# Node network: weights split into 16-bit parts ahead of it, first and third layer as three 16-bit products, the third later on PE

## The chip, the core and the metric

The kernel runs on one NeuronCore of a Trainium2 chip. PE multiplies matrices, DVE and ACT work element by element, POOL does a few preparations, SP issues the loads and stores. The metric is the device time of one execution in microseconds; less is better.

## What is computed

Four graph layers on 3125 nodes with 256 features; the change is in the third (`_L2_gnn_ref`): a sum over edges (the aggregation), then on every node a network of three layers (the node network) with two normalisations inside:

```python
def _ln(x, g, b):
    m = jnp.mean(x, axis=-1, keepdims=True)
    v = jnp.var(x, axis=-1, keepdims=True)
    return (x - m) * jax.lax.rsqrt(v + LN_EPS) * g + b
...
e = jax.nn.relu(ea @ ee_w1 + ee_b1) @ ee_w2 + ee_b2
msg = x[src] + e
agg = jax.ops.segment_sum(msg, dst, num_segments=n)
h = (1.0 + eps) * x + agg
h = jax.nn.relu(_ln(h @ w1 + b1, g1, be1))
h = jax.nn.relu(_ln(h @ w2 + b2, g2, be2))
y = h @ w3 + b3
out = x + y
out = _ln(out, bn_g, bn_b)
return jax.nn.relu(out)
```

`w1` is 256x1024, `w2` 1024x1024, `w3` 1024x256. All is float32.

## The kernel before

The 3125 nodes are 25 blocks of 125, a block's nodes on the partitions. Each stage is one function with a program for each engine; the engines wait for one another only through semaphores that count, and each works its own program strictly in the order written. Between stages all engines meet.

`stage_aggregate` with `finish == "gin"` is the aggregation: per block PE multiplies a 125x3125 piece of the adjacency matrix (`a_ring`, five slots, loaded by SP four blocks ahead) with the node features (L627), ACT and DVE take the result apart and together (L662, L685), and DVE writes the network's input into `y` (L696). It goes over the blocks in five groups of five.

`stage_mlp` is the node network. Before the blocks, SP loads `w1`, the row vectors `b1`, `b2`, `b3`, `bn_g`, `bn_b` spread over 125 partitions, four column vectors (`m_cols`), then `w2` in eight pieces through four slots, then `w3` (L1296 to L1309). ACT and DVE split each piece of `w2` into a 16-bit high and low part (L1445, L1555). SP then loads 50 small pieces (`loops`), POOL changes them in two passes, and SP stores them back; nothing in the network waits for that.

Per block `b` the network does: DVE copies the input (`bring`, L1516), PE transposes it (`turn_input`, L1339), ACT copies the transposed input out (`head`, L1420), PE multiplies by `w1` in float32 (`first`, L1348: each float32 matmul is two passes in the trace). DVE adds the bias and forms statistics (`add_bias`, `factors`: L1497 to L1510, with a square root on ACT, `root`, L1424), ACT normalises (L1428), PE transposes (`turn`, L1355), ACT applies the rectifier twice, into `m_ut_hi` (16 bits) and `m_ut` (L1435, `turned`), DVE forms the low part (`low`, L1543). The second layer is three 16-bit products: high x high, high x low (`second_high`, L1364) and low x high (`second_low`, L1371), each for two halves `n` of 512 columns. Its result goes the same way through DVE, ACT and PE, and `third` (L1378) multiplies by `w3` in float32. `out` (L1520 to L1535) adds, normalises and writes the result.

The order on each engine is written out by hand in `part(b, begin, end)`, which mixes layer 1 of block `b + 1`, layer 2 of block `b` and layer 3 of block `b - 1`. On PE:

```python
turn(0, b); turn_input(b + 1)
second_high(b, 0); first(b + 1); second_low(b, 0)
turn(1, b - 1); third(b - 1)
second_high(b, 1); second_low(b, 1)
```

On DVE: second half of layer 2 of `b - 1`, its factors, `low(b)`, layer 1 of `b + 1` and its factors, `bring(b + 2)`, first half of layer 2 of `b`, `out(b - 1)`. On ACT: `turned` of layer 1 (high), root of layer 2, `head(b + 1)`, `turned` of layer 1 again, normalise and `turned` of layer 2 of `b - 1`, root and normalise of layer 1 of `b + 1`, root of `out`.

Of the kernel before, what the change touches and what calls it, by code (L numbers as in the profile page):

```python
# [12 lines left out]
F32 = mybir.dt.float32  # L13
# [16 lines left out]
GB = 5  # L30
# [528 lines left out]
def stage_aggregate(nc, k, name, ring, last_pass, parts, finish, w, bias, out_parts=None, rb1=None, eps=None):  # L559
# [6 lines left out]
    with ExitStack() as ctx:  # L566
# [18 lines left out]
        if gin:  # L585
            e_in = sb("e_in", [P, GB, D], F32)
            er = sb("er", [P, GB, D], F32)
            rb1row = sb("rb1", [P, D], F32)
            eps1 = sb("eps1", [P, 1], F32)
            s_e = [sem(f"e{i}") for i in range(GB)]  # L590
            s_er = sem("er")
            nw = 4
        with nc.Block() as block:
            @block.sync
            def _(sp):
# [5 lines left out]
                if gin:  # L601
                    for i in range(GB):
                        sp.dma_start(e_in[:, i, :], k.e_dram[i]).then_inc(s_e[i], 16)
                with sp.Fori(1, NG) as it:
                    for i in range(GB):
# [52 lines left out]
            def _(act):  # L658
                def step(s, i):
# [3 lines left out]
                    if at(s, 1):  # L663
# [3 lines left out]
                        act.copy(zt[:, slot(s, 1, i)], ps_t).then_inc(s_zt, 1)  # L667

                in_steps(act, step, 1)

            @block.vector
            def _(dve):
# [6 lines left out]
                def step(s, i, it=None):  # L679
# [7 lines left out]
                    if at(s, 2):  # L687
                        b = s - 2
                        dve.wait_ge(s_y, s - 1)
                        if gin:  # L690
# [6 lines left out]
                            dve.drain()  # L697
                            return
# [527 lines left out]
def stage_mlp(nc, k, w):  # L1226
# [8 lines left out]
    W2_SLOTS = 4  # L1235
    with ExitStack() as ctx:
        sb, sem = sb_of(nc, ctx), sem_of(nc, ctx)
        w1 = sb("m_w1", [128, 2, HID], F32)
        w2_in = sb("m_w2_in", [128, W2_SLOTS, HID], F32)
        w2_hi = sb("m_w2_hi", [128, KH, HID], F16)  # L1240
        w2_lo = sb("m_w2_lo", [128, KH, HID], F16)
# [9 lines left out]
        ut_hi = sb("m_ut_hi", [128, KH, P], F16)  # L1251
        ut_lo = sb("m_ut_lo", [128, KH, P], F16)
# [13 lines left out]
        s_uhi, s_ulo = sem("m_uhi"), sem("m_ulo")  # L1266
        s_win = [sem(f"m_win{n}") for n in range(W2_SLOTS)]
        s_w1, s_w3 = sem("m_w1"), sem("m_w3")
# [11 lines left out]
        with nc.Block() as block:  # L1280
# [14 lines left out]
            def _(sp):  # L1295
                sp.dma_start(w1[:], w["w1"].rearrange("(c p) n -> p c n", p=128)).then_inc(s_w1, 16)  # L1296
                w2_rows = w["w2"].rearrange("(c p) n -> p c n", p=128)
                for n, v in enumerate(("b1", "b2")):
                    sp.dma_start(rows[:, n, :], row_bcast(w[v], P, HID)).then_inc(s_w, 16)
                for n, v in enumerate(("b3", "bn_g", "bn_b")):  # L1300
                    sp.dma_start(rows3[:, n, :], row_bcast(w[v], P, D)).then_inc(s_w, 16)
                for n, v in enumerate(("g1", "be1", "g2", "be2")):
                    with nc.allow_non_contiguous_dma(reason="4 vectors of 1024"):
                        sp.dma_start(cols[:, n, :], w[v].rearrange("(c p) -> p c", p=128)).then_inc(s_w, 16)
                for c in range(KH):
                    if c >= W2_SLOTS:
                        sp.wait_ge(s_wlo, c - W2_SLOTS + 1)
                    sp.dma_start(w2_in[:, c % W2_SLOTS], w2_rows[:, c]).then_inc(s_win[c % W2_SLOTS], 16)
# [24 lines left out]
            def _(pe):  # L1333
                pe.wait_ge(s_w1, 16)

# [6 lines left out]
                def first(b, begin=False):  # L1342
# [3 lines left out]
                    for n in range(2):  # L1346
                        for c in range(2):
                            mm = pe.matmul(ps_m[0][:, n, :], ht[:, c, :], w1[:, c, n * 512:(n + 1) * 512],  # L1348
                                           start=(c == 0), stop=(c == 1))
# [9 lines left out]
                def second_high(b, n):  # L1359
                    for c in range(KH):  # L1360
                        if n == 0:
                            pe.wait_ge(s_uhi, b * KH + (c + 1))
                        for part_w in (w2_hi, w2_lo):
                            pe.matmul(ps_m[1][:, n, :], ut_hi[:, c, :], part_w[:, c, n * 512:(n + 1) * 512],  # L1364
                                      start=(c == 0 and part_w is w2_hi), stop=False, skip_group_check=True)

                def second_low(b, n):
                    for c in range(KH):
                        if n == 0 and c % 4 == 0:
                            pe.wait_ge(s_ulo, b * 2 + (c // 4 + 1))  # L1370
                        mm = pe.matmul(ps_m[1][:, n, :], ut_lo[:, c, :], w2_hi[:, c, n * 512:(n + 1) * 512],  # L1371
# [3 lines left out]
                def third(b):  # L1375
                    for c in range(KH):
                        pe.wait_ge(s_ut[1], b * KH + (c + 1))
                        mm = pe.matmul(ps_3, ut[:, 1, c, :], w3[:, c, :], start=(c == 0), stop=(c == KH - 1))  # L1378
                    mm.then_inc(s_mm[2], 1)

                def before():
                    turn_input(0)
                    first(0, begin=True)
                    pe.wait_ge(s_wlo, KH)
                    pe.wait_ge(s_w3, 16)

                def part(b, begin, end):
# [3 lines left out]
                    if not end:  # L1391
                        turn_input(b + 1)
# [22 lines left out]
            def _(act):  # L1415
                act.preload_act_table(ACT.Sqrt)

                def head(b):
                    act.wait_ge(s_tr0, b + 1)
                    act.copy(ht[:], ps_h).then_inc(s_ht, 1)  # L1420
# [18 lines left out]
                def before():  # L1439
# [3 lines left out]
                    for c in range(KH):  # L1443
                        act.wait_ge(s_win[c % W2_SLOTS], 16 * (c // W2_SLOTS + 1))
# [252 lines left out]
```

## Time and profile before

| what | us |
|---|---|
| three timed runs | 3533.75, 3530.82, 3532.80 |
| median | 3532.8 |
| span of the profiled execution | 3532.9 |
| PE busy in the span | 3059.7 (87%) |
| DVE busy | 2462.4 (70%) |
| ACT busy | 1369.0 (39%) |
| POOL busy | 81.2 (2%) |

The page gives no time for the profiled execution beside its span. Busy shares are means over stages with different limits. Times in the rows are us from the span's start. The aggregation of the third layer stands at about 1965 to 2139 us of the span, the node network at about 2139 to 2690.

### The profile page before, as it was taken

Reading aid. Unit: us, or ns where it says so; the run is one execution under the profiler, and the core shown is the slowest. Engines: PE = TensorE matmul, PEld = TensorE weight load, DVE = VectorE, ACT = ScalarE, POOL = GpSimd, SP = SyncE. Lnnn points to the kernel's source line nnn. Section 1 sums busy time; section 2 is a strip of 40 time slices with the busy share of each in tenths; the row PEclk is TensorE's granted clock in tenths of the full one; section 3 lists DMA queues with packets and bytes.
Section 4 is the critical chain, followed back from the end, with each engine's and each line's share of the span. In section 5 each row is a group of like instructions: output and inputs, shape, how many; then the busy total and the mean of one; then the engine's idle time right before and its main releaser. Section 6 shows DMA issues by size and latency. Waiting matters only on the chain. (4 is left out here: it accounts for less than half of the span.)

```text
span 3532.9 us, 69769 instructions
## 1 busy us (share of the span) xinstructions
PE 3059.7 (87%) x22966; PEld 2396.7 (68%) x22967; DVE 2462.4 (70%) x4800; ACT 1369.0 (39%) x2718; POOL 81.2 (2%) x91
## 2 busy tenths in 40 slices
PE   3999999999779999967888795999996789868885
PEld 3999989888746565646677463666664577747674
DVE  4999999999833232268997334665656799769995
ACT  1333333333310000125555113555554566635553
POOL 0000000001100000000000001000000000000000
PEclk9999999999989999988999897999998899979997
DMA  1112222323333333315321333100001533043411
GB/s 59 35 45 72 71 80 83 106 91 107 110 125 124 105 120 111 109 53 182 118 91 43 129 116 105 18 0 0 0 0 52 174 118 98 25 157 119 126 55 37
DMA packets 188096, 297.61 MB, mean 84 GB/s; under 512 B 27008, under 2 KB 166519, under 8 KB 188024
## 3 DMA queue, kind: packets, MB, share of 16 engines
q1 hardware_dynamic: 179624, 253.53, 23.2%
q0 software_dynamic: 8400, 43.21, 3.2%
q8 instruction: 35, 0.57, 0.1%
q14 instruction: 37, 0.30, 0.0%
HBM read 248.73 MB, written 47.96 MB: 84 GB/s over the span
## 5 line engine op out<-in xcount | busy, mean ns | idle before, releaser
L1213 PE MATMUL ps<-h_att,t_p 125*125 125x257 f32 x3750 | 860.9, 388 | 98.9 <-DVE t_p L1170 79.8
L1213 PEld LDWEIGHTS ps<-h_att,t_p 125*125 125x125 f32 x3750 | 691.1, 189 | 261.0 <-DVE t_p L1170 139.5
L445 PE MATMUL ps<-dst_hot,src_hot 125*128 125x125 f16 x11150 | 653.5, 218 | 0.9
L445 PEld LDWEIGHTS ps<-dst_hot,src_hot 125*128 125x128 f16 x11150 | 633.7, 97 | 15.8 <-DVE src_hot L335 12.8
L335 DVE TENSOR_SCALAR src_hot<-src_iota,src_f 125x3200 f16<-125x3200 f16 x446 | 466.6, 1046 | 0.0
L1067 ACT ACTIVATE t_e<-t_rrow,q 125x625 f32<-125x625 f32 x375 | 306.0, 816 | 346.1 <-DVE t_x L1158 339.1
L385 ACT ACTIVATE r_hi<-ps 125x512 f16<-125x512 f32 x223 | 134.7, 604 | 532.3 <-PE ps L427 532.3
L1170 DVE SCALAR_TENSOR_TENSOR t_p<-t_x,t_counts 125x625 f32<-125x625 f32 x375 | 302.0, 805 | 37.5 <-PE ps L1213 26.2
L1158 DVE TENSOR_TENSOR t_x<-t_e 125x625 f32<-125x625 f32 x375 | 301.1, 803 | 37.7 <-ACT t_e L1069 33.6
L627 PE MATMUL ps<-parts_a,a_ring 125*125 125x512 f16 x1250 | 282.4, 383 | 48.7 <-DMA g_bias<-in_L_gnn_b 48.7
L1069 ACT ACTIVATE t_e<-t_rrow,q_slope 125x625 f32<-125x625 f32 x375 | 300.6, 802 | 0.0
L627 PEld LDWEIGHTS ps<-parts_a,a_ring 125*125 125x125 f16 x1250 | 172.2, 138 | 148.2 <-DMA g_bias<-in_L_gnn_b 49.4
L685 DVE TENSOR_TENSOR g_z<-ps,g_z_lo 125x256 f32<-125x256 f32 x75 | 31.8, 425 | 335.1 <-ACT g_z_lo L662 335.1
L1096 DVE SCALAR_TENSOR_TENSOR m_qmax<-m_masks,q,m_qmax 125x625 f32<-125x625 bf16 x288 | 249.3, 866 | 2.7
L662 ACT ACTIVATE g_z_lo<-ps 125x256 f32<-125x256 f32 x75 | 28.8, 384 | 479.9 <-PE ps L629 479.9
L1435 ACT ACTIVATE m_ut<-ps,m_cols 128x125 f32<-128x125 f32 x400 | 145.6, 497 | 69.0 <-PE ps L1355 69.0
L627 PE MATMUL ps<-parts_c,a_ring 125*125 125x512 f16 x625 | 141.0, 383 | 33.5 <-DMA gi_eps<-in_L_gnn_eps 33.5
L1364 PE MATMUL ps<-m_w_hi,m_ut_hi 128*125 128x512 f16 x400 | 153.9, 385 | 0.4 <-ACT m_ut_hi L1435 0.3
L338 DVE SCALAR_TENSOR_TENSOR r_lo<-ps,r_hi 125x512 f16<-125x512 f32 x223 | 153.8, 690 | 0.2 <-ACT r_hi L385 0.2
L1364 PE MATMUL ps<-m_w_lo,m_ut_hi 128*125 128x512 f16 x400 | 152.6, 382 | 0.0
L425 PE MATMUL ps<-w_hi_e,f_hilo 128*125 128x256 f16 x448 | 111.9, 274 | 45.1 <-DVE f_hilo L316 45.1
L627 PE MATMUL ps<-parts_b,a_ring 125*125 125x512 f16 x625 | 141.2, 383 | 6.0 <-DMA g_bias<-in_L_gnn_b 6.0
(219 smaller groups left out, 3874.1 us busy)
## 6 DMA issues: line engine op xcount, KB each, us to landing
a_ring<-a_dram SPq DMA_DIRECT2D x100, 781.2 KB, 4.3
m_masks<-m_dram SPq DMA_DIRECT2D x75, 781.2 KB, 6.2
t_counts<-a_dram SPq DMA_DIRECT2D x75, 781.2 KB, 4.5
ea<-in_eaT SPq DMA_DIRECT2D x224, 125.0 KB, 2.1
a_dram<-a_out POOLq DMA_DIRECT2D x25, 781.2 KB, 4.6
m_dram<-m_out POOLq DMA_DIRECT2D x25, 781.2 KB, 3.8
m_w_in<-in_L_gnn_w SPq DMA_DIRECT2D x8, 512.0 KB, 5.0
xs<-in_x SPq DMA_DIRECT2D x1, 3125.0 KB
```

The costliest lines, as they stand in the source:

```text
L335: dve.tensor_scalar(src_hot[:, i], k.src_iota[0:P], src_f[:, bass.ds(j * 2 + i, 1)], None, ALU.is_equal).then_inc(s_hot, 1)
L338: dve.scalar_tensor_tensor(r_lo[:], mlp[:], 0.0, r_hi[:, :, 0:D], ALU.max, ALU.subtract).then_inc(s_rlo, 1)
L445: mm = pe.matmul(chunk(c), src_hot[:, i, c, :], dst_hot[:, i, :], start=False, stop=False, skip_group_check=True)
L627: pe.matmul(k.ps[0:P, bank, :], a_ring[0:P, i, c * P:(c + 1) * P], parts[:, c, :], start=(c == 0), stop=False)
L1067: act.activation(e[:, m, 0, :], rrow[:, 0].rearrange("p j n -> p (j n)"), ACT.Exp, bias=k.q[:, c:c + 1])
L1069: act.activation(e[:, m, 1, :], rrow[:, 1].rearrange("p j n -> p (j n)"), ACT.Exp, bias=k.q_slope[:, c:c + 1]).then_inc(s_e, 1)
L1096: dve.scalar_tensor_tensor(qmax[:], chunk(masks, c), k.q[:, c:c + 1], qmax[:], ALU.add, ALU.max).then_inc(s_max, 1)
L1158: dve.tensor_tensor(x[:, c % 2].rearrange("p j n -> p (j n)"), e[:, m, 0, :], e[:, m, 1, :], ALU.max).then_inc(s_x, 1)
L1170: dve.scalar_tensor_tensor(p[:, p_slot(c)], x[:, c % 2], 1.0, chunk(counts, c), ALU.min, ALU.mult).then_inc(s_p, 1)
L1213: mm = pe.matmul(k.ps[0:P, j, 0:D + 1], p[:, p_slot(c), j, :], k.h[:, c, :], start=(c == 0), stop=(c == NB - 1))
L1364: pe.matmul(ps_m[1][:, n, :], ut_hi[:, c, :], part_w[:, c, n * 512:(n + 1) * 512], start=(c == 0 and part_w is w2_hi), stop=False, skip_gr ...
L1435: act.activation(ut_hi[:, c, :] if high else ut[:, l, c, :], ps_u[:, c // 4, c % 4, :], ACT.Relu, bias=cols[:, 2 * l + 1, c:c + 1], scale= ...
```

## The change

A new class `MlpWeights` holds the 16-bit parts of `w1` and `w2`, the column vectors and a row maximum `ymax`; it is created ahead of the aggregation. During the aggregation SP loads `w1` and `w2` in ten pieces into two staging slots, ACT forms the high and DVE the low part of one piece in two of five blocks, and DVE takes the largest magnitude of each row of `y`. In the network the input is scaled by it, its high part is ACT's copy and its low part a subtraction on DVE (`low_input`); `first` and `third` are three 16-bit products each. DVE splits the third layer's input (`third_parts`). `third` moves on PE behind `second_high(b, 1)`. `w3` is split at the network's start.

```diff
 stage_aggregate, sync:
+                    for q in range(2):
+                        sp.dma_start(staged[:, q], mw.w1[:, q]).then_inc(mw.s_in[q], 16)
+                    for n, v in enumerate(mw.vectors):
+                            sp.dma_start(mw.cols[:, n, :], v).then_inc(mw.s_cols, 16)
...
+                        if gin and i >= 3:
+                            q = i - 3
+                            sp.wait_ge(mw.s_lo, it * 2 + (q - 1))
+                            sp.dma_start(staged[:, q], mw.w2[:, bass.ds(it * 2 + (q - 2), 1)].rearrange("p a n -> p (a n)")
+                                         ).then_inc(mw.s_in[q], 16)
 scalar, after block i of a group:
+                    if gin and it is not None and i in (1, 3):
+                        act.wait_ge(mw.s_in[q], it * 16 + 16)
+                        act.mul(blk(mw.hi, it * 2 + q), staged[:, q], mw.SCALE).then_inc(mw.s_hi, 1)
 vector:
+                            dve.tensor_reduce(col(mw.ymax, b), blk(k.y, b), AX.X, ALU.max, apply_absolute_value=True)
...
+                def low_weights(i, it=0):
+                    dve.wait_ge(mw.s_hi, it * 2 + (q + 1))
+                    dve.scalar_tensor_tensor(blk(mw.lo, it * 2 + q), staged[:, q], mw.SCALE, blk(mw.hi, it * 2 + q), ALU.mult,
+                                             ALU.subtract).then_inc(mw.s_lo, 1)
 stage_mlp, tensor:
-                            mm = pe.matmul(ps_m[0][:, n, :], ht[:, c, :], w1[:, c, n * 512:(n + 1) * 512],
-                                           start=(c == 0), stop=(c == 1))
+                            for part_w in (w1_hi, w1_lo):
+                                pe.matmul(ps_m[0][:, n, :], ht_hi[:, c, :], part_w[:, c, half],
+                                          start=(c == 0 and part_w is w1_hi), stop=False, skip_group_check=True)
+                        if n == 0:
+                            pe.wait_ge(s_htlo, b + 1)
+                        for c in range(2):
+                            mm = pe.matmul(ps_m[0][:, n, :], ht_lo[:, c, :], w1_hi[:, c, half], start=False, stop=(c == 1),
...
-                        pe.wait_ge(s_ut[1], b * KH + (c + 1))
-                        mm = pe.matmul(ps_3, ut[:, 1, c, :], w3[:, c, :], start=(c == 0), stop=(c == KH - 1))
+                        if c % 4 == 0:
+                            pe.wait_ge(s_ulo3, b * 2 + (c // 4 + 1))
+                        for part_w in (w3_hi, w3_lo):
+                            pe.matmul(ps_3, ut_hi[:, 1, c, :], part_w[:, c, :], start=(c == 0 and part_w is w3_hi), stop=False,
+                        mm = pe.matmul(ps_3, ut_lo[:, 1, c, :], w3_hi[:, c, :], start=False, stop=(c == KH - 1),
...
                         turn(1, b - 1)
+                        pe.wait_ge(s_read[1], b * 2)
+                    second_high(b, 1)
+                    if not begin:
...
                         third(b - 1)
-                        pe.wait_ge(s_read[1], b * 2)
-                    second_high(b, 1)
                     second_low(b, 1)
 scalar:
+                    act.wait_ge(s_w3, 16)
+                    act.mul(w3_hi[:], w3[:], WS).then_inc(s_whi, 1)
 vector:
+                def low_input(b):
+                    dve.wait_ge(s_ht, b + 1)
+                    dve.tensor_tensor(ht_lo[:], ps_h, ht_hi[:], ALU.subtract).then_inc(s_htlo, 1)
...
+                def third_parts(b):
+                    if not isinstance(b, int) or b >= 1:
+                        dve.wait_ge(s_mm[2], b)
+                    for m in range(2):
+                        half = slice(m * 4, (m + 1) * 4)
+                        dve.wait_ge(s_ut[1], b * KH + 4 * (m + 1))
+                        dve.tensor_scalar(ut_hi[:, 1, half], ut[:, 1, half], 1.0, None, ALU.mult)
+                        dve.drain()
+                        dve.tensor_tensor(ut_lo[:, 1, half], ut[:, 1, half], ut_hi[:, 1, half],
+                                          ALU.subtract).then_inc(s_ulo3, 1)
...
+                    if not end:
+                        low_input(b + 1)
                     low(b)
                     if not end:
                         add_bias(0, b + 1, (0, 1))
                         factors(0, b + 1)
                         if not isinstance(b, int) or b + 2 < NB:
                             bring(b + 2)
+                    if not begin:
+                        third_parts(b - 1)
                     add_bias(1, b, (0,), begin=begin)
```

Three places show how the instructions move. The first is PE, in the loop over blocks, from the low products of the second layer's first half on (`m_un` is the normalised row, `m_w` with `m_ut` the third layer, `m_w_hi` and `m_w_lo` the second weight's parts). Before:

```order
L1371 MATMUL ps<-m_w_hi,m_ut_lo 125x512 x4
L1355 MATMUL ps<-ident,m_un 128x125 x8
L1377 REGISTER_ALU
L1378 MATMUL ps<-m_w,m_ut 125x256
...
L1364 MATMUL ps<-m_w_hi,m_ut_hi 125x512
L1364 MATMUL ps<-m_w_lo,m_ut_hi 125x512
```

With the change (`mw_hi`, `mw_lo` are now the second weight's parts, `m_w_hi` and `m_w_lo` the third's):

```order
L1422 MATMUL ps<-mw_hi,m_ut_lo 125x512 x8
L1406 MATMUL ps<-ident,m_un 128x125 x8
L1415 MATMUL ps<-mw_hi,m_ut_hi 125x512
L1415 MATMUL ps<-mw_lo,m_ut_hi 125x512
...
L1431 MATMUL ps<-m_w_hi,m_ut_hi 125x256
L1431 MATMUL ps<-m_w_lo,m_ut_hi 125x256
L1433 MATMUL ps<-m_w_hi,m_ut_lo 125x256
```

The third layer, eight products before and 24 now, has gone from ahead of the 16 high products to behind them, and only the eight low products of the half follow it.

The second place is DVE in the same loop, from the reciprocal of the first layer's factors (`m_rs`) to the first step of `out` (`m_r`). Before:

```order
L1484 RECIPROCAL m_rs<-m_rs 125x1
L1510 SCALAR_TENSOR_TENSOR m_rs<-m_mv,m_rs 125x1
L1516 ISA
L1516 TENSOR_SCALAR m_hin<-y 125x256
L1493 ISA
L1497 SCALAR_TENSOR_TENSOR m_u<-ps,m_rows 125x512
L1504 BN_STATS m_st<-m_u 125x6
L1520 TENSOR_TENSOR m_r<-ps,m_rows 125x256
```

With the change:

```order
L1543 RECIPROCAL m_rs<-m_rs 125x1
L1569 SCALAR_TENSOR_TENSOR m_rs<-m_mv,m_rs 125x1
L1575 ISA
L1575 TENSOR_SCALAR m_hin<-y,m_scale_in 125x256
L1617 ISA
L1618 TENSOR_SCALAR m_ut_hi<-m_ut 128x500
L1620 TENSOR_TENSOR m_ut_lo<-m_ut,m_ut_hi 128x500
...
L1556 SCALAR_TENSOR_TENSOR m_u<-ps,m_rows 125x512
L1563 BN_STATS m_st<-m_u 125x6
L1584 SCALAR_TENSOR_TENSOR m_r<-ps,m_rows 125x256
```

The two pairs of the third layer's parts stand between the copy of the input block and the first half of the second layer.

The third place is SP at the network's start. Before:

```order
L1296 DMA m_w<-in_L_gnn_w 128x2x1024
L1299 DMA m_rows<-in_L_gnn_b 125x1024 x2
L1301 DMA m_rows<-in_L_gnn_b 125x256
L1301 DMA m_rows<-in_L_gnn_bn_g 125x256
L1301 DMA m_rows<-in_L_gnn_bn_b 125x256
...
L1308 DMA m_w_in<-in_L_gnn_w 128x1024 x8
L1309 DMA m_w<-in_L_gnn_w 128x8x256
L1311 DMA loops<-a_dram 125x125
```

With the change:

```order
L1351 DMA m_rows<-in_L_gnn_b 125x1024
L1352 DMA m_rows<-in_L_gnn_b 125x1024
L1354 DMA m_rows<-in_L_gnn_b 125x256
L1354 DMA m_rows<-in_L_gnn_bn_g 125x256
L1354 DMA m_rows<-in_L_gnn_bn_b 125x256
L1355 DMA m_w<-in_L_gnn_w 128x8x256
L1357 DMA loops<-a_dram 125x125
```

The first and the second weight and the column vectors are no longer loaded here; the third weight and the loops follow directly on the row vectors.

## Rows read from the trace of the kernel before

**Rows 1.** Stretches: length; busy PE, PEld, DVE, ACT, POOL; clock; DMA share; GB/s.
```profile
2140.00:2182.00 42.00, 10.20 (x24) 5.55 (x25) 13.01 (x17) 13.03 (x20) 0.04 (x1) 0.58 0.64 195
2302.00:2402.00 100.00, 99.39 (x462) 65.87 (x460) 61.05 (x148) 59.34 (x155) 0.00 (x0) 1.00 0.00 0
```

**Rows 2.** Timeline of one block, PE: start, length, engine, line, operation, [idle before].
```profile
2404.47 3.60 PE L1348 MATMUL ps<-m_w,m_ht 128*125 128x512 f32 x8
...
2407.90 1.89 PE L1371 MATMUL ps<-m_w_hi,m_ut_lo 128*125 128x512 f16 x8
...
2409.63 1.02 PE L1355 MATMUL ps<-ident,m_un 125*128 125x125 f32 x8
...
2410.77 3.72 PE L1378 MATMUL ps<-m_w,m_ut 128*125 128x256 f32 x16
...
2419.51 1.02 PE L1355 MATMUL ps<-ident,m_un 125*128 125x125 f32 x8
```

**Rows 3.** Timeline of the same block, DVE.
```profile
2401.00 0.69 DVE L1497 SCALAR_TENSOR_TENSOR m_u<-ps,m_rows 125x512 f32<-125x512 f32 x1 [0.42 <-issue]
...
2402.84 0.15 DVE L1482 TENSOR_SCALAR m_rs<-m_mv 125x1 f32<-125x1 f32 x1
...
2413.27 0.16 DVE L1484 RECIPROCAL m_rs<-m_rs 125x1 f32<-125x1 f32 x1 [1.96 <-ACT m_rs L1424]
...
2413.65 0.29 DVE L1516 TENSOR_SCALAR m_hin<-y 125x256 f32 x1
...
2415.24 0.41 DVE L1520 TENSOR_TENSOR m_r<-ps,m_rows 125x256 f32<-125x256 f32 x1
...
2415.84 0.42 DVE L1522 TENSOR_TENSOR m_r<-m_r,xs 125x256 f32<-125x256 f32 x1 [0.18 <-issue]
...
2416.33 0.43 DVE L1524 BATCH_NORM_STATS2 m_st<-m_r 125x6 f32<-125x256 f32 x1
...
2420.69 0.69 DVE L1497 SCALAR_TENSOR_TENSOR m_u<-ps,m_rows 125x512 f32<-125x512 f32 x1 [0.42 <-issue]
```

**Rows 4.** Timeline of the same block, ACT.
```profile
2403.28 0.41 ACT L1420 COPY m_ht<-ps 128x250 f32<-128x250 f32 x1
...
2410.26 2.88 ACT L1435 ACTIVATE m_ut<-ps,m_cols 128x125 f32<-128x125 f32 x8 [2.66 <-PE ps L1355]
```

**Rows 5.** Prices: timeline of PE elsewhere; DVE group (mean ns); a tile's durations.
```profile
304.08 0.27 PE L425 MATMUL ps<-w_hi_e,f_hilo 128*125 128x256 f16 x1
304.19 0.27 PE L427 MATMUL ps<-w_low_e,f_low 97*125 97x256 f16 x1
...
L126 DVE CAST pairs<-pairs_i 100x500 f32<-100x500 int32 x1 | 0.4, 422 | 2.7 <-DMA pairs_i<-in_dst 2.7
...
L1543 DVE TENSOR_TENSOR m_ut_lo<-m_ut,m_ut_hi x50: 665/680/6101, 2184.0 to 2662.4; 128x500 f16<-128x500 f32 x50
```

**Rows 6.** Timeline of the network's start.
```profile
2158.31 0.17 DVE L1549 TENSOR_SCALAR m_cols<-m_cols 128x16 f32<-128x16 f32 x1 [18.57 <-DMA m_cols<-in_L_gnn_be]
...
2162.21 1.24 ACT L1428 ACTIVATE m_un<-m_u,m_rs 125x1024 f32<-125x1024 f32 x1 [0.47 <-DVE m_rs L1510]
...
2163.36 3.88 ACT L1445 ACTIVATE m_w_hi<-m_w_in 128x1024 f16<-128x1024 f32 x4
...
2178.27 1.54 PEld L1355 LDWEIGHTS ps<-ident,m_un 125*128 125x128 f32 x8 [27.66 <-DVE m_w_lo L1555]
...
2179.47 2.88 ACT L1435 ACTIVATE m_ut_hi<-ps,m_cols 128x125 f16<-128x125 f32 x8 [3.23 <-PE ps L1355]
```

**Rows 7.** Three more stretches, columns as in the first group.
```profile
2145.00:2146.00 1.00, 0.54 (x2) 0.38 (x2) 0.00 (x0) 0.37 (x1) 0.00 (x0) 0.50 0.30 123
2208.00:2212.00 4.00, 2.12 (x6) 1.34 (x7) 3.91 (x4) 0.00 (x0) 1.29 (x1) 0.50 0.17 33
2804.00:2808.00 4.00, 3.23 (x16) 2.48 (x15) 3.90 (x6) 2.32 (x4) 0.00 (x0) 1.00 0.93 292
```

**Rows 8.** DVE group of the aggregation: busy us, mean ns, idle before.
```profile
L685 DVE TENSOR_TENSOR gi_z<-ps,gi_z_lo 125x256 f32<-125x256 f32 x25 | 10.6, 425 | 102.7 <-ACT gi_z_lo L662 102.7
```

More of the change, by code:

```diff
@@ L556, in load, with __init__, stage_aggregate @@
         sp.dma_start(self.tile[:, i, :], src).then_inc(self.loaded[i], 16)
-def stage_aggregate(nc, k, name, ring, last_pass, parts, finish, w, bias, out_parts=None, rb1=None, eps=None):
+class MlpWeights:
+    SCALE = 64.0
+    MANY = 2 + HID // 128
+    def __init__(self, nc, ctx, w):
+        sb, sem = sb_of(nc, ctx), sem_of(nc, ctx)
+        self.w1 = w["w1"].rearrange("(c p) n -> p c n", p=128)
+        self.w2 = w["w2"].rearrange("(c p) n -> p c n", p=128)
+        self.vectors = [w[v].rearrange("(c p) -> p c", p=128) for v in ("g1", "be1", "g2", "be2")]
+        self.hi = sb("mw_hi", [128, self.MANY, HID], F16)
+        self.lo = sb("mw_lo", [128, self.MANY, HID], F16)
+        self.cols = sb("mw_cols", [128, 4, HID // 128], F32)
+        self.ymax = sb("mw_ymax", [P, NB], F32)
+        self.s_in = [sem("mw_in0"), sem("mw_in1")]
+        self.s_hi, self.s_lo, self.s_cols = sem("mw_hi"), sem("mw_lo"), sem("mw_cols")
+def stage_aggregate(nc, k, name, ring, last_pass, parts, finish, w, bias, out_parts=None, rb1=None, eps=None, mw=None):
     gin = finish == "gin"
@@ L658, in _, with step @@
             def _(act):
-                def step(s, i):
+                def step(s, i, it=0):
                     if at(s, 0):
@@ L667, in step @@
                         act.copy(zt[:, slot(s, 1, i)], ps_t).then_inc(s_zt, 1)
-                in_steps(act, step, 1)
+                    if gin and it is not None and i in (1, 3):
+                        q = i // 2
+                        act.wait_ge(mw.s_in[q], it * 16 + 16)
+                        act.mul(blk(mw.hi, it * 2 + q), staged[:, q], mw.SCALE).then_inc(mw.s_hi, 1)
+                for i in range(GB):
+                    step(i, i)
+                with act.Fori(1, NG) as it:
+                    for i in range(GB):
+                        step(it * GB + i, i, it)
+                step(NB, 0, None)
             @block.vector
@@ L717, in _ @@
                         step(it * GB + i, i, it)
+                        if gin and i in (1, 3):
+                            low_weights(i, it)
                 for i in range(2):
@@ L1265, in stage_mlp @@
         s_ut = [sem("m_ut1"), sem("m_ut2")]
-        s_uhi, s_ulo = sem("m_uhi"), sem("m_ulo")
-        s_win = [sem(f"m_win{n}") for n in range(W2_SLOTS)]
-        s_w1, s_w3 = sem("m_w1"), sem("m_w3")
+        s_uhi, s_ulo, s_ulo3 = sem("m_uhi"), sem("m_ulo"), sem("m_ulo3")
+        s_w1, s_w3, s_htlo = sem("m_w1"), sem("m_w3"), sem("m_htlo")
         s_whi, s_wlo, s_cols = sem("m_whi"), sem("m_wlo"), sem("m_cols")
@@ L1295, in _ @@
             def _(sp):
[L1296 to L1299, printed above, removed]
+                sp.dma_start(rows[:, 0, :], row_bcast(w["b1"], P, HID)).then_inc(s_w1, 16)
+                sp.dma_start(rows[:, 1, :], row_bcast(w["b2"], P, HID)).then_inc(s_w, 16)
                 for n, v in enumerate(("b3", "bn_g", "bn_b")):
                     sp.dma_start(rows3[:, n, :], row_bcast(w[v], P, D)).then_inc(s_w, 16)
[L1302 to L1308, printed above, removed]
                 sp.dma_start(w3[:], w["w3"].rearrange("(c p) n -> p c n", p=128)).then_inc(s_w3, 16)
@@ L1434, in turned @@
                             act.wait_ge(s_tr[l], b * 2 + (c // 4 + 1))
-                        act.activation(ut_hi[:, c, :] if high else ut[:, l, c, :], ps_u[:, c // 4, c % 4, :], ACT.Relu,
+                        act.activation(ut_hi[:, 0, c, :] if high else ut[:, l, c, :], ps_u[:, c // 4, c % 4, :], ACT.Relu,
                                        bias=cols[:, 2 * l + 1, c:c + 1],
@@ L1574, in _ @@
                 factors(1, NB - 1)
+                third_parts(NB - 1)
                 out(NB - 1)
@@ L1646, in program @@
         k.y = sb("y", [P, NB, D], F32)
+        mid = ExitStack()
+        w = {v: ins["L2_gnn_" + v] for v in (
+            "w1", "w2", "w3", "b1", "b2", "b3", "g1", "be1", "g2", "be2", "bn_g", "bn_b")}
+        mw = MlpWeights(nc, mid, w)
         with ExitStack() as gin:
@@ L1651, in program @@
             stage_aggregate(nc, k, "gi", ring, True, pa, "gin", ins["L2_gnn_ee_w2"], ins["L2_gnn_ee_b2"],
-                            rb1=ins["L2_gnn_ee_b1"], eps=ins["L2_gnn_eps"])
-        stage_mlp(nc, k, {v: ins["L2_gnn_" + v] for v in (
-            "w1", "w2", "w3", "b1", "b2", "b3", "g1", "be1", "g2", "be2", "bn_g", "bn_b")})
+                            rb1=ins["L2_gnn_ee_b1"], eps=ins["L2_gnn_eps"], mw=mw)
+        stage_mlp(nc, k, w, mw)
+        mid.close()
         recycle(nc)
```

82 lines of the change are left out of this document (51 added, 31 removed).

## The prediction

> **What bounds the kernel now.** I read three views, from the whole to one block. The stretches come first [rows 1]: from 2140 to 2182 us, the start of the node network, PE is busy 10.20 of 42 us, while from 2302 to 2402 it is busy 99.39 of 100 us at a granted clock of 1.00. So the network has a slow start and then blocks that PE bounds.
>
> The timeline of one of these blocks, PE's rows [rows 2], shows what fills them. I count from the block's start, the transposes of the first layer; those of the next block begin at 2419.51. DVE's first row of a block repeats after 2420.69 - 2401.00 = 19.69 us [rows 3], so this block began at 2399.82. First layer of the next block: 2404.47 to 2407.90, 3.43 us for 8 float32 passes of 512 columns. Eight low products of the second layer: 2407.90 to 2409.63, 1.73 us, 0.216 each. Then transposes (1.14 with a short wait), then from 2410.77 to 2419.51 8.74 us: the third layer and 24 products of 0.216 (5.18), which leaves 3.56 for the third layer.
>
> DVE [rows 3] is to be read as a chain: half of the second layer of the block before (2401.00) with its statistics (2402.84), much waiting, the reciprocal (2413.27, 1.96 us after the wait for ACT began), the copy of an input block (2413.65), and the output chain, 2415.24 to the next block's 2420.69: 5.45 us with the loop's branch. Today this chain starts some 15.4 us into a block and ends 1.2 us after the next one has begun, which nobody waits for. ACT [rows 4] copies the input at 2403.28 and turns the second layer from 2410.26.
>
> **The change, part by part.** *PE's products.* A 16-bit product of 256 columns follows the one before after 0.11 us (304.08, 304.19 [rows 5]; same shape, weights changing each time). First layer: 12 x 0.216 = 2.59 for 3.43. Third: 24 x 0.11 = 2.64 for 3.56. If PE stayed the bound, a block would be 4.64 + 2.59 + 1.73 + 1.14 + 2.64 + 5.18 = 17.92 us, 1.77 less than now.
>
> *DVE's new work.* Per block: the low part of the input (250 columns), and for each half of the third layer's input a rounding to 16 bits and a subtraction, both of 500 columns. The subtraction has its twin, 0.68 [rows 5]. The rounding has none here; I take 0.42, the conversion of 100x500 [rows 5], which also goes from a 4-byte type with no second tensor. Its ends: 0.29 (the copy of 256 columns [rows 3]) and 0.68. Between them lies a wait for the result before: 2415.84 + 0.42 to 2416.33, a gap of 0.07 [rows 3]. So a half costs 0.42 + 0.08 + 0.68 = 1.18, and new work is some 2.8 us beside DVE's 61.05 of 100 us, or 12.0 a block [rows 1]. It fits 17.9 us by sum. It does not fit by order. The Trainium skill ("VectorE: DVE Perf Modes", The DRAIN you can't avoid) says that after each DVE operation a flush of about its duration less 266 ns keeps the next one out; by it this half would cost some 0.5 us more. The gap of 0.07 after an operation of 0.42 speaks against it, and the sum goes by the row.
>
> *The new loop of waits.* On DVE the new parts stand behind the factors and the copy, which wait for ACT's root, and that comes behind all eight turned pieces. In a block without any lag PE would finish its high products at 4.64 + 2.59 + 1.73 + 0.86 + 3.45 = 13.3 us and then wait for the first half. The copy before it ends today at 2413.94, 14.1 us in, with the first layer's gain at 13.3 to 13.4; with 1.2 for the half PE stalls 1.3 us. Then the third layer ends only 1.73 us before the block, so the output chain starts some 4 us later than now and pushes the next block's first DVE step to about 4 us after its start. ACT's root waits for that step, ACT's input copy stands behind the root, PE's first layer behind the copy. So a closed loop, around which everything waits:
> - third layer's end to the output chain 0.3 (today's wait of DVE for PE after a last product, an estimate), output chain and branch 5.45 [rows 3];
> - half a layer and its statistics, 2401.00 to 2402.99: 1.99 [rows 3]; root, copy (0.41) and hand-over 0.58 [rows 4];
> - first layer 2.59, low products 1.73 [rows 2];
> - transposes to ACT, 2409.63 to 2410.26: 0.63; the turned pieces and the root, 2410.26 to 2413.27: 3.01; reciprocal to copy 0.38; copy 0.30 [rows 2 to 4];
> - first half of the parts 1.18, hand-over 0.05; third layer 2.64.
>
> Sum 20.83, 1.14 more than now. With the ends of the rounding's price 20.7 to 21.1. The 22 spacings from block 2 to block 24 give +25.1 us (+22 to +31).
>
> *The start.* Today PE waits 27.66 us for the last low part of the second weight (2178.27), and ACT turns the first piece at 2179.47 [rows 6]. The network began about 2139.5 (DVE's row at 2158.31 was idle for 18.57, behind its first copy). Now it begins 0.5 later (a reduction is added to the last step before). DVE forms scales and copies the input, PE transposes it, ACT copies it, and the first layer runs without waiting for its weight: some 1.5 + 0.7 + 0.5 us (estimates, the steady rows at half clock) and 12 x 0.43 = 5.2, together 8 us, to 2148. From there to the normalised rows it is 2158.31 to 2162.21 + 1.24, 5.1 us, so 2153. But ACT scales the third weight before it turns anything: 2048 columns at 3.88/4 = 0.97 per 1024 [rows 6] is 1.94 us. That weight is loaded behind five row vectors, 1.375 MB. While these run now, 30% of the DMA engines are busy and 123 GB/s move [rows 7]: 11.2 us. If the third weight's share on those engines comes behind them (0.33 MB, 2.7 us), it lands at 2140 + 1.5 + 11.2 + 2.7 = 2155.4, and ACT turns at 2157.4: **22 us saved**. If it doesn't, the first layer sets the time, ACT turns at 2155 and 24.5 are saved; I take 22, since a third of the engines is what the row shows. The Trainium skill ("DMA: Bandwidth & Descriptors", Why a DMA increments its semaphore by 16 and not by 1) says that a transfer runs on the largest number up to 16 that divides its outer dimensions, 5 for 125 partitions, and that each engine takes descriptors in ring order. With it the landing is the later one, and 30% of 16 engines agrees with five.
>
> *Block 0 and 1.* Block 0 saves 0.84 in the first layer and has no third; block 1 has no lag at its start but the stall: -0.4 together. POOL's two passes over the loops move forward with the loads that they wait for, and meet block 1 as they do now.
>
> *The end.* The last output chains come 3.4 us later behind the late third layer, the parts stand alone before the last third layer (2.5), and the last block starts with the lag (1.3): +7.
>
> *The aggregation.* 14 transfers on SP, ten scalings of 0.97 on ACT, ten low parts and 25 reductions on DVE. PE waits for none: DVE is idle 102.7 / 25 = 4.1 us per block before its first step [rows 8], and 0.43, in two of five blocks some 1.2 more, goes into that. The four vectors of single elements hold SP some 9 us before the first ring load (now they do so in the network's start); the ring's five slots are full then. If this cover were gone, ten pairs would cost 2.2 us each: +22.
>
> Sum: -22 - 0.4 + 25.1 + 7 = +9.7. The profiled span is 3532.9 us and the median of the three runs 3532.8, so nothing is to be scaled: **3543 us**.
>
> **The rivals.**
> - *The loop doesn't close, PE stays the bound* (the other side: faster). It decides by whether the first half of the parts is there when the high products end, 13.3 us into the block. For it: DVE's busy sum, 14.8 of 17.9. Against it: the reciprocal behind ACT's root, which DVE must have first, comes 13.4 us into the block today. Then 23 spacings save 1.77 each, 22 come from the start, 2.5 are lost at the end: 3473. Chance 0.09.
> - *The stall comes, but the lag is not carried on*: a block is 13.3 + 1.3 + 2.64 + 1.73 = 19.0, 22 spacings save 0.7, total 3532.9 - 22 - 0.4 - 15.4 + 7 = 3502. It needs DVE to catch up 4 us a block, which I don't see. 0.06.
> - *The clock falls in the stalls.* After PE's idle 4.6 us around 2207 the clock was 0.50, the lower level of 1.2 GHz; in 2804 to 2808, with 0.77 of 4 us idle, it stayed at 1.00 [rows 7]. The new stalls, about 1.9 and 1.3 us, lie between. If the low products ran at half clock, 22 x 1.73 = 38 more: 3581. 0.05.
> - *The aggregation pays for the split*: +22, 3565. 0.04.
> - *Each DVE step keeps the next one out for its duration less 0.27 us*: 0.15 and 0.41 more around the loop, 22 x 0.56 = 12, 3555. The gap of 0.07 is against it. 0.02. (The Trainium skill's section on the drain, named above, has it so.)
> - My forecast: 0.74.
>
> **How the numbers follow.** A measurement of this kernel can tell about 0.2%, 7 us, from no change. My case lies between 3530 and 3556 by the bounds of the rounding (-3 to +6), the start (-2.5 to +2) and the end (some 4 either way): 0.03 of its 0.74 below 3526, 0.25 within 7 us, 0.46 above. Faster: 0.09 + 0.06 + 0.03 = 0.18. Same: 0.25. Slower: 0.46 + 0.05 + 0.04 + 0.02 = 0.57. The range takes in my case, the second rival and half of the fourth: 3502 to 3562; it leaves out 0.09, 0.05 and 0.02.
>
> **What the profile will show.** Right: the first turned piece at about 2157; blocks 20.8 us apart with PE busy some 85%, waiting for ACT's input copy at the first layer (1.7) and for DVE's parts at the third (1.3); the output chain starting after the third layer and crossing the block's border. Wrong: blocks under 19.7 us, a clock below 1.00 in them, or a first turned piece after 2165.

## The result, and the profile after

The changed kernel takes 3549.02 us (median of four runs, 3548.12 to 3550.29), the kernel before 3531.81 beside it: 1.0049 times as long, 95% interval 1.0035 to 1.0064, or +17.2 us. The forecast was 3543 (+10), range 3502 to 3562.

Two stretches of the profile after, columns as in [rows 1], show gain and loss. At the start of the network PE works 28.12 us where it had 10.20. In the blocks it works 86.82 of 100 us where it had 99.39, at an unchanged granted clock of 1.00.

```profile
2140.00:2182.00 42.00, 28.12 (x117) 17.25 (x115) 20.16 (x30) 17.86 (x41) 8.07 (x2) 0.78 0.36 88
2302.00:2402.00 100.00, 86.82 (x483) 59.16 (x481) 68.62 (x161) 56.77 (x147) 0.00 (x0) 1.00 0.00 0
```

The timeline of one block after, in the form of [rows 2 to 4], engine by engine; [rows 2] shows no wait of PE. PE, with its two large new waits in brackets (a third, for ACT's turned pieces, is 0.27 us):

```profile
2415.63 0.43 PE L1394 MATMUL ps<-mw_hi,m_ht_hi 128*125 128x512 f16 x1 [1.50 <-ACT m_ht_hi L1480]
...
2418.28 1.94 PE L1422 MATMUL ps<-mw_hi,m_ut_lo 128*125 128x512 f16 x8
2420.05 1.02 PE L1406 MATMUL ps<-ident,m_un 125*128 125x125 f32 x8
...
2425.60 0.32 PE L1431 MATMUL ps<-m_w_hi,m_ut_hi 128*125 128x256 f16 x1 [1.08 <-DVE m_ut_lo L1620]
...
2428.27 1.89 PE L1422 MATMUL ps<-mw_hi,m_ut_lo 128*125 128x512 f16 x8
```

DVE, from the start of one output chain (L1584) to the next:

```profile
2407.44 0.42 DVE L1584 SCALAR_TENSOR_TENSOR m_r<-ps,m_rows 125x256 f32<-125x256 f32 x1 [0.45 <-PE ps L1433]
...
2412.06 0.43 DVE L1600 BATCH_NORM_STATS2 stats<-xs  x1 [0.17 <-issue]
2413.04 0.69 DVE L1556 SCALAR_TENSOR_TENSOR m_u<-ps,m_rows 125x512 f32<-125x512 f32 x1 [0.55 <-issue]
2413.82 0.69 DVE L1563 BATCH_NORM_STATS2 m_st<-m_u 125x6 f32<-125x512 f32 x1
...
2414.87 0.15 DVE L1541 TENSOR_SCALAR m_rs<-m_mv 125x1 f32<-125x1 f32 x1
...
2423.68 0.16 DVE L1543 RECIPROCAL m_rs<-m_rs 125x1 f32<-125x1 f32 x1 [1.52 <-ACT m_rs L1484]
...
2424.11 0.35 DVE L1575 TENSOR_SCALAR m_hin<-y,m_scale_in 125x256 f32 x1
2424.38 0.41 DVE L1618 TENSOR_SCALAR m_ut_hi<-m_ut 128x500 f16<-128x500 f32 x1
2424.87 0.68 DVE L1620 TENSOR_TENSOR m_ut_lo<-m_ut,m_ut_hi 128x500 f16<-128x500 f32 x1
...
2428.47 0.42 DVE L1584 SCALAR_TENSOR_TENSOR m_r<-ps,m_rows 125x256 f32<-125x256 f32 x1 [0.46 <-PE ps L1433]
```

ACT, which hands DVE's lateness on to PE (the copy L1480 stands behind the root L1484) and turns the second layer for DVE (L1495):

```profile
2415.06 0.20 ACT L1484 ACTIVATE m_rs<-m_rs 125x1 f32<-125x1 f32 x1 [2.22 <-DVE m_rs L1541]
2415.21 0.37 ACT L1480 CAST m_ht_hi<-ps 128x250 f16<-128x250 f32 x1
...
2420.68 2.88 ACT L1495 ACTIVATE m_ut<-ps,mw_cols 128x125 f32<-128x125 f32 x8 [1.19 <-PE ps L1406]
```

Read in order of time, the rows close a ring: output chain and branch 2407.44 to 2413.04 (5.60); half a layer, root and copy, to PE at 2415.63 (2.59); first layer to 2418.28 (2.65); low products to 2420.05 (1.77); transposes to ACT at 2420.68 (0.63); turned pieces and root, to the reciprocal at 2423.68 (3.00); factors and copy to 2424.38 (0.70); the first half of the parts, to PE at 2425.60 (1.22); third layer to 2428.27 (2.67); next output chain at 2428.47 (0.20). The sum is 21.03 us, the distance from one L1584 to the next.

Where the 17 us went, each stretch from row to row of the two profiled executions:

| stretch | before | after | change | forecast |
|---|---|---|---|---|
| aggregation's first product to the network's first load | 174.32 | 174.64 | +0.3 | +0.5 |
| to ACT's first turned piece | 40.09 | 20.82 | -19.3 | -22.5 |
| to ACT's input copy in block 1 | 20.06 | 19.50 | -0.6 | -0.4, with the next row |
| to the copy in block 2 | 26.63 | 29.09 | +2.5 | |
| 20 blocks on (19.68 and 21.04 each) | 393.60 | 420.73 | +27.1 | +22.8 |
| to the network's last step on DVE | 69.78 | 77.46 | +7.7 | +9.3 |

The forecast column spreads the prediction's terms over these stretches: the start is its 22 and the 0.5 by which the network begins later, and two of its 22 spacings stand in the last row. The measured changes add up to +17.7. The spans differ by 13.8 only, as the profiled execution of before was late already when its aggregation began (1965.06 us, after 1960.77; in the ten runs below 1960.3 to 1963.8, one of them a variant of the kernel before at 1961.3), in code that the change does not touch. The runs' medians fit the sum.

### The profile page after: what moved, and what is told of

It reads as the page before. It is cut to its first block and busy times, and to the rows that moved or that the text cites. A ratio compares the mean times of both kernels' runs of the same rounds, so it can differ in the third digit from the quotient of the medians.

```text
span 3546.7 us, 70620 instructions
## 1 busy us (share of the span) xinstructions
PE 3026.2 (85%) x23266; PEld 2390.5 (67%) x23267; DVE 2539.5 (72%) x4957; ACT 1375.6 (39%) x2721; POOL 73.7 (2%) x91
## 5 line engine op out<-in xcount | busy, mean ns | idle before, releaser
L1415 PE MATMUL ps<-mw_hi,m_ut_hi 128*125 128x512 f16 x400 | 154.8, 387 | 12.2 <-ACT m_ut_hi L1495 12.0
L1495 ACT ACTIVATE m_ut<-ps,mw_cols 128x125 f32<-128x125 f32 x400 | 144.3, 474 | 38.4 <-PE ps L1406 38.4
L1415 PE MATMUL ps<-mw_lo,m_ut_hi 128*125 128x512 f16 x400 | 153.3, 383 | 0.0
```

Of the source, the lines that this page charges most:

```text
L1415: pe.matmul(ps_m[1][:, n, :], ut_hi[:, 0, c, :], part_w[:, c, n * 512:(n + 1) * 512], start=(c == 0 and part_w is w2_hi), stop=False, skip ...
L1495: act.activation(ut_hi[:, 0, c, :] if high else ut[:, l, c, :], ps_u[:, c // 4, c % 4, :], ACT.Relu, bias=cols[:, 2 * l + 1, c:c + 1], sca ...
```

## The experiments

Theories: **the closed loop** of the forecast sets the blocks' pace; or it doesn't, and the price lies in a single wait, in DVE's sum of work, or in the lateness of the third layer alone.

**The third layer put back** (e1):

```diff
+ third(b): ut[:, 1, c, :], w3[:, c, :], 8 float32 products, between turn(1, b - 1) and second_high(b, 1)
- third_parts(b - 1)
```

(Shortened: the scale of the output and ACT's wait for its buffer change with the call.)

> The changed kernel with the third layer alone put back: eight float32 products from m_ut at their old place on PE, no third_parts; the split in the aggregation, the 16-bit first layer and the scaled third weight's parts (now unused) stay. Closed loop (my theory): the loop ran through the late third layer and its parts, so it is gone and PE bounds a block again, at the old 19.68 us less what the first layer saves, 3.43 - 2.64 = 0.79: 18.9 us, against 21.04 in the changed kernel. 21 spacings x 2.14 = 45, and 6 to 7 us come back at the end: 3549 - 52 = 3497, faster than both. Rival A (the first layer's low input, which waits for DVE, is what holds PE): blocks stay above 20.5, total 3535 or more. Rival B (DVE has too much work in sum): DVE loses 2.2 us of 14.5 a block, period about 18.8 as well, but then a step of DVE costs its time wherever it stands, which the two runs with an added step tell.

Measured: 3492.25 us, 0.9888 of before (0.9873 to 0.9903), 57 less than the change; blocks 18.82 to 18.85 us apart; PE again full:

```profile
2302.00:2402.00 100.00, 99.28 (x501) 69.97 (x500) 66.31 (x159) 62.20 (x161) 0.00 (x0) 1.00 0.00 0
```

So the start and the 16-bit first layer together gain 40 us over the kernel before, and the third layer's part alone costs 57. Rival A is out, as the low input of the first layer is still there; rival B falls with e4 below, where one more step of DVE costs nothing.

**The third layer early, in 16 bits** (e2):

```diff
  turn(1, b - 1)
+ third(b - 1)
  second_high(b, 1)
- third(b - 1)
  second_low(b, 1)
```

> The changed kernel with the third layer, still three 16-bit products, at its old place on PE, ahead of the second half's high products. Closed loop: PE now waits for DVE's parts with 16 products (3.45 us) less in between, so the wait at the third layer grows from 1.1 to some 4.7 us, the wait for the input copy goes (the output chain starts earlier), block about 22.4 us: 3549 + 21 x 1.35 = 3577. Rival (the lateness of the third layer alone makes the lag, and early it would be gone): block at most 19.5, total about 3515.

Measured: 3615.12 us, 1.0233 of before (1.0217 to 1.0249); blocks 23.9 us apart. The rival is out: early is worse. The wait is as long as expected, but the block 1.5 us longer. One block's first product of the third layer, the first product behind that layer, and two stretches:

```profile
2415.06 0.47 PE L1431 MATMUL ps<-m_w_hi,m_ut_hi 128*125 128x256 f16 x1 [4.54 <-DVE m_ut_lo L1619]
...
2419.27 0.38 PE L1415 MATMUL ps<-mw_hi,m_ut_hi 128*125 128x512 f16 x1
```

```profile
2412.00:2415.00 3.00, 0.00 (x0) 0.00 (x0) 1.68 (x6) 2.35 (x5) 0.00 (x0) 0.97 0.00 0
2415.00:2418.00 3.00, 2.94 (x14) 2.94 (x15) 2.31 (x5) 0.00 (x0) 0.00 (x0) 0.50 0.00 0
```

After the stall the clock is 0.50, the lower level of 1.2 GHz, and the third layer takes from 2415.06 to 2419.27, 4.21 us, instead of 2.67. That is the missing 1.5 us a block.

**One more DVE step, in the loop or beside it** (e3, e4):

```diff
 e3, end of out(b):
+ dve.tensor_tensor(spare[:], blk(k.xs, b), blk(k.xs, b), ALU.add)
 e4, scales(0, b), ahead of the wait for the root:
+ dve.tensor_tensor(spare[:], blk(k.xs, NB - 1), blk(k.xs, NB - 1), ALU.add)
```

> The changed kernel with one more DVE step of 125x256 (two float32 inputs, 0.42 us, 0.5 with its gap) at the end of the output chain; its result is not used. Closed loop: it lies on the loop, so every block takes 0.5 us more, 21.54 us, 22 x 0.5 = +11: 3560. Rival (no loop, PE waits for something else, and DVE has 6 us of idle time a block): no change, 3549.

> The changed kernel with the same DVE step (125x256, two float32 inputs, 0.5 us with its gap) between the variance of the first layer and the wait for ACT's root, where DVE idles 1.5 us a block; its result is not used. Closed loop: not on the loop, the idle time takes it: block 21.04 us as in the changed kernel, 3549. Rival (DVE's sum of work sets the block): +0.5 a block, 3560, as where the step stands in the output chain.

Measured: e4 3548.71 us, blocks 21.04; e3 3577.15, 1.0126 of before (1.011 to 1.0141), so +28 and not +11. Beside the loop the step is free, so DVE's sum of work is not the bound. In the loop, 9 of the 20 steady blocks take 21.53 to 21.59 us, 0.5 more as expected, and the other 11 take 23.17 to 23.19. Two blocks of e3, one of each kind: PE's wait at the first layer, then the clock just behind it.

```profile
2406.11 0.43 PE L1395 MATMUL ps<-mw_hi,m_ht_hi 128*125 128x512 f16 x1 [2.00 <-ACT m_ht_hi L1481]
...
2429.30 0.43 PE L1395 MATMUL ps<-mw_hi,m_ht_hi 128*125 128x512 f16 x1 [2.00 <-ACT m_ht_hi L1481]
```

```profile
2408.00:2410.00 2.00, 2.00 (x6) 1.07 (x5) 0.85 (x2) 1.97 (x4) 0.00 (x0) 0.50 0.00 0
...
2431.00:2433.00 2.00, 2.00 (x11) 1.15 (x9) 1.29 (x3) 2.00 (x4) 0.00 (x0) 1.00 0.00 0
```

The wait is 2.00 us in both, 1.50 in the changed kernel. In the first the clock then falls to the lower level and the block loses another 1.64 us (23.18 - 21.54), in the second it holds. So it is in all of them: from 1.5 to 4.0 us behind the end of this wait the clock is 0.50 to 0.55 in the 11 long blocks and 1.00 in the 9 short ones. What decides between them is not shown; the waits are the same. 20 x 0.5 + 11 x 1.64 = 28. So the term of the loop was right, and the third rival of the prediction, the clock, stood half a microsecond of stall away.

**Only ACT's part of the loop cut** (e5), and **the loop opened** (e6). In e5 two lines of ACT change places, `head(b + 1)` ahead of `root(1, b - 1)`. In e6 (each line of the cut lists calls in their order):

```diff
 scalar:
+ head(b + 1); turned(0, b); root(1, b - 1); normalise(1, b - 1)
- root(1, b - 1); head(b + 1); turned(0, b); normalise(1, b - 1)
 vector (variance and factors: the halves of factors, ahead of and behind the root):
+ low_input(b + 1); add_bias(1, b - 1, (1,)); variance(1); low(b); factors(1, b - 1)
+ add_bias(0, b + 1, (0, 1)); variance(0); add_bias(1, b, (0,)); third_parts(b - 1)
+ factors(0, b + 1); bring(b + 2); out(b - 1)
- add_bias(1, b - 1, (1,)); factors(1, b - 1); low_input(b + 1); low(b)
- add_bias(0, b + 1, (0, 1)); factors(0, b + 1); bring(b + 2)
- third_parts(b - 1); add_bias(1, b, (0,)); out(b - 1)
```

> The changed kernel with two lines of ACT exchanged: the copy of the transposed input (head) ahead of the root of the second layer. Closed loop: only ACT's part of it is cut. PE starts the first layer at once, then waits behind four products (0.86 us) for the input's low part, which still stands on DVE behind the output chain and the second layer's factors; the copy (0.37) and its hand-overs leave the loop. So a block loses 0.25 to 0.45 of its 21.04 us, 20.6 to 20.8, and the total 5 to 10: 3541. Rival (the wait for ACT's copy, 1.5 us a block, is the price and goes with the copy): 19.5 us a block, 3516.

> The changed kernel with the same work in another order on DVE and ACT. DVE: low input first, then the second half of the second layer and its variance, low(b), the reciprocal; first layer's and second layer's first half, then the third layer's parts, and only then the wait for the first layer's root. ACT: copy of the input and rectifier ahead of the second layer's root. Nothing of PE's work or order changes. Closed loop: the parts no longer stand behind ACT's root and PE's first layer no longer behind the output chain, so PE bounds a block again: 17.9 us by the products, 18.6 with what is left of waits (some 0.6 for the second layer's normalised rows). 21 spacings x 2.4 = 51, the lag at the end gone, 2 to 5: 3549 - 54 = 3495, and at 18.0 us a block 3482. Rival (DVE's sum, 14.5 us of work with its gaps, or the parts' latency sets the pace): 19.5 us or more, 3515.

Measured: e5 3539.90 us, 1.0022 of before (1.0013 to 1.0031), blocks 20.71. PE's wait of 1.50 us is not gone: most of it, 1.12 us, now stands behind the first four products and is a wait for DVE:

```profile
2413.25 0.65 PE L1399 MATMUL ps<-mw_hi,m_ht_lo 128*125 128x512 f16 x2 [1.12 <-DVE m_ht_lo L1580]
```

e6 3486.59 us, 0.9869 of before (0.9854 to 0.9884), 62 less than the change with the same work on every engine; blocks 18.42 us apart. PE is the bound, and DVE now waits for it at the output chain, 1.15 us:

```profile
2302.00:2402.00 100.00, 98.20 (x560) 68.56 (x559) 77.59 (x186) 61.70 (x158) 0.00 (x0) 1.00 0.00 0
```

```profile
2400.06 0.42 DVE L1585 SCALAR_TENSOR_TENSOR m_r<-ps,m_rows 125x256 f32<-125x256 f32 x1 [1.15 <-PE ps L1433]
...
2418.48 0.42 DVE L1585 SCALAR_TENSOR_TENSOR m_r<-ps,m_rows 125x256 f32<-125x256 f32 x1 [1.15 <-PE ps L1433]
```

**The third weight loaded sooner** (e7), and **both** (e8):

```diff
  rows[:, 0] <- b1
+ w3
  rows[:, 1] <- b2; rows3 <- b3, bn_g, bn_b
- w3
```

> The changed kernel with the third weight's load second in SP's queue, behind the first bias alone instead of behind all five row vectors. If the start is set by the third weight's share on the DMA engines that the row vectors keep (my theory), it lands some 8 to 10 us earlier, before the normalised rows of block 0 are there; ACT scales it after them and turns the first piece some 6 us earlier: 3549 - 6 = 3543. Rival A (the loads share the engines evenly, order does not matter): 3549. Rival B (the first bias, which DVE waits 4 us for, now lands later for the load beside it): the start gains 2 us or nothing.

> Both edits together, the order that opens the loop and the third weight's earlier load. They touch different stretches (blocks; start), so their gains add: about 60 less than the changed kernel, 3489, and faster than the kernel before by about 43.

Measured: e7 3540.38 us, 1.0019 of before (1.001 to 1.0028), 9 less than the change. In the profiles the first turned piece stands 190.5 us behind the aggregation's first product, 195.5 in the changed kernel: 5.0 us, the rest is beyond what these runs tell. The changed kernel's start, SP's issue, DVE's first step, ACT:

```profile
2139.27 4.95 SPq L1355 DMA_DIRECT2D m_w<-in_L_gnn_w  x1
...
2142.92 1.28 DVE L1556 SCALAR_TENSOR_TENSOR m_u<-ps,m_scale_out,m_rows 125x1024 f32<-125x1024 f32 x1 [4.17 <-DMA m_rows<-in_L_gnn_b]
...
2154.42 1.91 ACT L1504 ACTIVATE m_w_hi<-m_w 128x2048 f16<-128x2048 f32 x1 [6.38 <-DMA m_w<-in_L_gnn_w]
2156.23 2.87 ACT L1495 ACTIVATE m_ut_hi<-ps,mw_cols 128x125 f16<-128x125 f32 x8
```

and the stretches in which its loads run:

```profile
2139.00:2143.00 4.00, 3.61 (x12) 1.76 (x10) 0.08 (x1) 0.00 (x0) 0.00 (x0) 0.71 0.31 92
...
2146.00:2150.00 4.00, 1.91 (x9) 1.91 (x10) 0.68 (x4) 1.44 (x2) 0.00 (x0) 0.50 1.00 252
2150.00:2154.40 4.40, 0.44 (x3) 0.04 (x1) 0.00 (x0) 0.00 (x0) 0.00 (x0) 0.50 0.35 104
```

In e7 ACT finds the weight there and scales it without a wait:

```profile
2150.88 1.90 ACT L1504 ACTIVATE m_w_hi<-m_w 128x2048 f16<-128x2048 f32 x1
```

So order in the queue counts, and rival A is out. The shares 0.31, 1.00, 0.35 read as the forecast had it: a third of the engines works on the row vectors, all of them once the third weight is issued, then a third again on what it left there. That reading is argued, not tested: SP was also held at the issue of the third weight, from 2139.27 to 2144.22, and e7 moves the issue as well. Against the issue alone speaks that the weight, 1 MB, landed some 10 us behind its end, while 252 GB/s moved at 2146 to 2150. e8: 3482.29 us, 0.9857 of before (0.9841 to 0.9872), 67 less than the change and 50 less than before; it beats both kernels.

**POOL's passes left out** (e9, e10: the two `pool.tensor_tensor` of `stage_mlp`):

> The changed kernel without POOL's two passes over the loops (their loads and stores stay; the stored pieces are then unchanged, which alters the data of the next layer). Block 1 takes 29.09 us from the input copy of its start to the next, while POOL works 11.3 us and two of DVE's steps stretch to 3.4 and 6.5 us. Theory: POOL holds DVE there, so without it block 1 takes 20 to 21.1 us, a block of the loop, and the total falls by 8: 3541. Rival (block 1 is long for another reason, the third weight's low part or the first turn of the loop): it stays above 24 and the total at 3549.

> The kernel before, without the same two passes. There block 1 takes 26.63 us against 19.68 of the others. Theory: 19.7 without POOL, the total falls by 7: 3525. The two runs together say how much of the 2.46 us that block 1 lost by the change is POOL's (1.1 expected) and how much the loop's 1.36 that every block pays.

Measured: 3539.91 and 3523.69 us, beside 3530.77 for the kernel before. ACT's input copies around block 1, in e9 and in e10:

```profile
2178.39 0.40 ACT L1477 CAST m_ht_hi<-ps 128x250 f16<-128x250 f32 x1
2199.63 0.37 ACT L1477 CAST m_ht_hi<-ps 128x250 f16<-128x250 f32 x1
```

```profile
2195.23 0.40 ACT L1417 COPY m_ht<-ps 128x250 f32<-128x250 f32 x1
2214.97 0.40 ACT L1417 COPY m_ht<-ps 128x250 f32<-128x250 f32 x1
```

The first copy in each pair is block 1's: it takes 21.24 and 19.74 us without POOL. So the loop costs it 1.5 us already, and POOL's passes cost 7.85 after (29.09 - 21.24) and 6.89 before (26.63 - 19.74), 1.0 more. In the changed kernel, while POOL's two passes run, DVE's steps are stretched:

```profile
2173.93 5.63 POOL L1344 TENSOR_TENSOR loops<-loops,ident 125x3125 f16<-125x3125 f16 x1 [37.87 <-DMA loops_open<-m_dram]
2179.53 5.62 POOL L1345 TENSOR_TENSOR loops_open<-loops_open,others 125x3125 bf16<-125x3125 bf16 x1
```

```profile
2176.15 3.42 DVE L1569 SCALAR_TENSOR_TENSOR m_rs<-m_mv,m_rs 125x1 f32<-125x1 f32 x1
...
2179.82 6.45 DVE L1608 TENSOR_TENSOR m_ut_lo<-m_ut,m_ut_hi 128x500 f16<-128x500 f32 x2
```

In e9 the first of these rows takes 0.16 us, and the two steps of the second row 0.68 us each.

## Why the prediction was right, and where its sizes were off

The sign, the mechanism and the place were right: slower, by the closed loop, 3549.0 in the range around 3543. The misses of the table add up to 8 us on a forecast of 10, and the closed loop's own is 4.3 of 27. Step by step:

- **Prices on DVE.** Rounding 0.41 (taken 0.42), subtraction 0.68, gap 0.08, a pitch of the third layer's products of 0.11: as taken. The statistics, which need the half layer just written, start 0.09 us behind its end (2413.04 + 0.69 to 2413.82). The Trainium skill ("VectorE: DVE Perf Modes", The DRAIN you can't avoid) has a flush of about the step's duration less 266 ns behind each step, 0.42 us for this one, and says that a next step that is not held starts earlier. The trace shows 0.09 us, so the fifth rival's price is not paid here.
- **The loop.** 20.83 forecast, 21.04 measured. Leg by leg the misses are small: output chain and branch +0.15, first layer +0.06, low products +0.04, factors and copy +0.02, third layer +0.03, the rest within 0.1. Over 20 blocks they make +4.3. Two readings do not come out of the prediction's rows, and neither moves the sum by much. Root, copy and hand-over are set at 0.58, where [rows 3 and 4] give 0.70 to the copy's end alone (2402.99 to 2403.69); 0.61 was measured. The output chain's start "some 4 us later than now" is 2.8 by its own figures: it ended 1.2 us into the next block and was to end about 4 into it. e3 and e4 show that it is a loop, e5 that half a cut moves the wait, e6 that opening it frees PE.
- **The start**, mis-sized: forecast -22.5 up to the first turned piece, measured -19.3. The step that failed is the rate of the row vectors: 123 GB/s were taken from a stretch of before [rows 7], 92 are shown at 2139 to 2143. The 1.375 MB of row vectors and the 0.33 MB of the third weight behind them, if they went as the forecast has it, took 17.4 us (2137 to 2154.4), 98 GB/s in the mean, where the forecast allowed 13.9. Why the rate is lower than in the stretch of before is not shown. The gate itself, the third weight behind the row vectors, was the right one of the two that the prediction weighed: ACT waits for this load, and e7 moves the first turned piece by loading it sooner. The Trainium skill ("DMA: Bandwidth & Descriptors", Why a DMA increments its semaphore by 16 and not by 1) has a transfer run on the largest number up to 16 that divides its outer dimensions, five for 125 partitions. The shares of 0.31 and 0.35 agree with five of 16.
- **Blocks 0 and 1**, mis-sized: -0.4 forecast, +1.9 measured. The step said that block 1 has no lag at its start, but a stall. Block 1 pays the loop's 1.5 us, and for POOL's passes 1.0 more than before (e9, e10).
- **The end** with the last two blocks: +9.3 forecast, +7.7 measured.
- **The aggregation**: 0.5 forecast, 0.3 measured. Its cover held.
- **The base.** The sum was set on the span of 3532.9 and the median of 3532.8 as if they were one thing. In the profiled run of the change the time is 1.7 us above its span (3548.44, 3546.7), so the profiled execution of before, with its span of 3532.9, took about 3534.6 (an estimate), some 3 us above the median of 3531.8.
- **The rivals.** That the lag would not be carried on was wrong: blocks of 21.04 us and not 19.0, and e3 and e5 show the carrying. PE is the bound only where the third layer is put back (e1) or the order on DVE and ACT is changed (e6). The clock kept 1.00 in the blocks of the changed kernel, and that was partly luck: the prediction put the first stall at 1.7 to 1.9 us and the clock's rival at 0.05, 1.50 us were measured, and at 2.00 the clock fell in 11 of 20 blocks (e3). The price that it named, 1.73 us a block, is near the 1.64 of e3.

## What to carry to other kernels

A faster product that needs a new step on another engine should be costed by the order on that engine, not by its sum: DVE was busy 69 of 100 us here, and the ring through it still set the pace, since the new step stood behind one wait and in front of a chain that the next block needs. Where a chain of waits passes the loop's border, add up the ring: what a step in it takes is paid in every block (0.5 us in e3, and more where the clock fell). The same work in another order took 18.42 us a block instead of 21.04. What lies in the ring and what beside it is told by one idle step added at either place.

## What the runs showed that I had not expected

The stall at the first layer was harmless at 1.50 us a block and not at 2.00: with 0.5 us more, 11 of 20 blocks had the granted clock at 0.50 behind it and paid 1.64 us, three times the added step (e3). And the wait of 4.54 us in e2 cost another 1.54 us behind it in each block. What a step in such a ring costs can thus jump.
